# Three small moves in a one-core attention-value kernel: a first load cut at another place, score clipping behind two casts, and a block copy ahead of a cast

## What was changed

1. The two first loads, equal before, are cut otherwise: the first brings the k = 0 rows and W11's k = 0 part (768 columns, 384 KB), the second the rest: W21's k = 0 part, and the whole k = 1 half (1280 columns, 640 KB). Both casts of W21's parts on ScalarE now wait for the second load.
2. On ScalarE `clip_scores(1)` comes after the casts `hi(T2, 2)` and `hi(B22, 2)` and no longer ahead of them.
3. On ScalarE `copy_out21(3)` comes ahead of the cast `hi(B11, 5)` and no longer behind it.

```diff
+FIRST = ROWS + 256
...
-            for k in range(2):
-                sp.dma_start(work[1][:, k, :], first_t[k]).then_inc(first_loaded[k], 16)
+            for k, at in enumerate((slice(0, FIRST), slice(FIRST, 2 * HALF))):
+                sp.dma_start(work[1][:, 0:2, :].rearrange("p k n -> p (k n)")[:, at], first_t[:, at]).then_inc(
+                    first_loaded[k], 16)
...
             def first_w_part(form, k):
-                act.wait_ge(first_loaded[k], 16)
+                act.wait_ge(first_loaded[1], 16)
                 nc.scalar.copy(wv_hi[:, form, k, :], first_w[form][:, k, :]).then_inc(wv_hi_ready[form], 1)
...
             hi(B11, 3)
-            clip_scores(1)
             hi(T2, 2)
             hi(B22, 2)
+            clip_scores(1)
             hi(B21, 3)
...
             copy_b11(4)
+            copy_out21(3)
             hi(B11, 5)
-            copy_out21(3)
             hi(T2, 4)
...
-        "first_t": np.stack([np.concatenate([x_t[0, Q11, :, k * ROWS:(k + 1) * ROWS]]
+        "first_t": np.concatenate([np.concatenate([x_t[0, Q11, :, k * ROWS:(k + 1) * ROWS]]
                                             + [wv_blocks[:, n, k * 256:(k + 1) * 256] for n in (0, 2)], axis=1)
-                             for k in range(2)]),
+                             for k in range(2)], axis=1),
```

## The program it belongs to

```python
def reference(x, cond_1024, Wq, bq, Wk, bk, Wv, bv, Wo, bo):   # L0_cond_ names shortened
    q = cond_1024[:, None, :] @ Wq.T + bq                       # (2, 1, 512)
    k = x @ Wk.T + bk                                           # (2, 2048, 512)
    v = x @ Wv.T + bv
    q, k, v = (split into 16 heads of 32)
    scores = jnp.einsum('bhqd,bhkd->bhqk', q / jnp.sqrt(32), k)[:, :, 0, :]
    attn = jnp.clip(scores, 0.0, 1.0)
    context = attn[..., None] * v
    return x + (heads joined)(context) @ Wo.T + bo
```

## The kernel as it stood

| | before |
|---|---|
| time, median of 3 runs | 179.57 us (179.1 to 179.7) |
| the profiled execution: its own time | 178.98 us |
| its span in the profile | 177.2 us |
| TensorE (PE) busy | 172.3 us, 97% of the span |
| VectorE (DVE) busy | 158.2 us, 89% |
| ScalarE (ACT) busy | 109.9 us, 62% |
| share of PE in the chain that ended last | 90% |
| PE's waits, all of them | 0.8 us at the start, 0.6 us (bank_x L327), 0.5 us (bank_y L327, for ACT work L589) |
| granted TensorE clock | 1.0 of full speed throughout |

### One profiled run, no edit

The page is one execution under the profiler, slowest core; times in us unless marked ns, Lnnn a source line. Parts: engine busy times, 40 slices in busy tenths (PEclk is TensorE's granted clock), DMA queues, the critical chain, the costliest instruction groups (busy, mean ns, idle before and its releaser), DMA issues.

```text
span 177.2 us, 2441 instructions
## 1 busy us (share of the span) xinstructions
PE 172.3 (97%) x859; PEld 134.6 (76%) x859; DVE 158.2 (89%) x163; ACT 109.9 (62%) x150; POOL 10.7 (6%) x16
## 2 busy tenths in 40 slices
PE   8999999999999899999999899999999999999993
PEld 2786867787788688877887788876888888888883
DVE  0997499989998899999699699999999999999963
ACT  3739697974488856662469944774289744767300
POOL 0000000000000020220000010111000010111000
PEclk9999999999999999999999999999999999999999
DMA  6999940099800799997003927099304315277844
GB/s 213 367 369 414 415 167 0 0 265 404 374 0 0 210 405 350 242 186 124 0 0 85 359 118 118 4 142 149 66 0 102 111 13 105 19 114 122 214 185 179
DMA packets 7307, 29.72 MB, mean 168 GB/s; under 512 B 1088, under 2 KB 1472, under 8 KB 6976
## 3 DMA queue, kind: packets, MB, share of 16 engines
q1 hardware_dynamic: 5568, 23.29, 36.1%
q0 software_dynamic: 1728, 6.29, 21.1%
HBM read 19.61 MB, written 14.68 MB: 194 GB/s over the span
## 4 chain that ended last, share of the span: by engine, by line
PE 90%; issue 4%; DVE 2%; ACT 2%; ACTq 0%; DVEq 0%
PE bank_y L327 9%; PE bank_y L329 9%; PE bank_y L331 9%; PE bank_x L327 8%; PE bank_x L329 8%; PE bank_x L331 8%; PE bank_z L327 5%; PE bank_z L329 5%; PE bank_z L331 5%; PE bank_x L412 5%; PE score_bank L395 4%; PE bank_z L412 3%; PE bank_z L454 2%; PE bank_x L430 2%; PE bank_y L430 2%
## 5 line engine op out<-in xcount | busy, mean ns | idle before, releaser
L553 ACT CAST form_hi<-work 128x1024 fp32r<-128x1024 f32 x28 | 29.0, 1054 | 16.3 <-DVE work L812 5.6
L796 DVE TENSOR_TENSOR form_lo<-work,form_hi 128x1024 fp32r<-128x1024 f32 (+1 forms) x30 | 35.3, 1185 | 2.9 <-ACT form_hi L553 2.9
L589 ACT ACTIVATE work<-bank_y,const 128x512 f32<-128x512 f32 x30 | 20.0, 687 | 17.6 <-PE bank_y L331 17.6
L327 PE MATMUL bank_x<-form_hi,wo_hi 128*128 128x512 f32 x52 | 20.3, 391 | 0.6 <-issue 0.6
L589 ACT ACTIVATE work<-bank_x,const 128x512 f32<-128x512 f32 x24 | 15.8, 686 | 7.2 <-PE bank_x L331 7.1
L329 PE MATMUL bank_x<-form_lo,wo_hi 128*128 128x512 f32 x52 | 20.2, 389 | 0.0
L331 PE MATMUL bank_x<-form_hi,wo_lo 128*128 128x512 f32 x52 | 20.2, 389 | 0.0
L782 POOL DMA_DIRECT2D out_t<-work x12 | 10.5, 875 | 151.9 <-DVE work L823 142.6
L812 DVE SCALAR_TENSOR_TENSOR work<-relu,work 128x1024 f32<-128x1024 f32 x16 | 19.2, 1218 | 0.0
L327 PE MATMUL bank_y<-form_hi,wv_hi 128*128 128x512 f32 x48 | 19.0, 396 | 0.0
L796 DVE TENSOR_TENSOR form_lo<-x_home,form_hi 128x1024 fp32r<-128x1024 f32 x15 | 18.3, 1220 | 0.8 <-ACT form_hi L620 0.8
(11 more groups left out here) (133 smaller groups left out, 343.5 us busy)
## 6 DMA issues: line engine op xcount, KB each, us to landing
x_home<-x_t SPq DMA_DIRECT2D x16, 512.0 KB, 6.7
out_t<-x_t SPq DMA_DIRECT2D x12, 512.0 KB, 8.6
out_t<-work POOLq DMA_DIRECT2D x12, 512.0 KB, 5.1
relu<-relu SPq DMA_DIRECT2D x12, 128.0 KB, 2.3
work<-first_t SPq DMA_DIRECT2D x2, 512.0 KB, 3.8
work<-wq_t SPq DMA_DIRECT2D x2, 512.0 KB, 8.2
work<-wk_t SPq DMA_DIRECT2D x2, 512.0 KB, 11.4
work<-wo_t SPq DMA_DIRECT2D x1, 1024.0 KB, 15.3
```

The lines of the kernel that those rows point to most:

```text
L327: pe.matmul(bank[:, j, :], hi, form_hi[:, kind, k, :], start=k == 0 and not grows, stop=False, skip_group_check=grows)
L553: nc.scalar.copy(flat(form_hi, kind), raw(kind, phase)).then_inc(hi_ready[kind], 1)
L589: nc.scalar.activation(result_set(phase)[:, q, j * ROWS:(j + 1) * ROWS], of[:, j, :], ACT.Identity, bias=bias[:, tile:tile + 1], scale=sca ...
L796: return nc.vector.tensor_tensor(to, of, hi.bitcast(F32), ALU.subtract)
```

## Measured

The kernel needs nearly the same time, 0.36% less.

The changed kernel takes 178.75 us, the median of 22 runs, against 179.66 us in 22 runs of the kernel before. The ratio is 0.9964 with a 95% interval of 0.995 to 0.9978; of 179.66 us that is 0.65 us less (0.4 to 0.9). The two medians lie 0.91 us apart, just above the top of that interval: the runs of the changed kernel scatter upwards, from 178.55 to 180.59 us, and the ratio is taken from all of them.

A forecast was written before the change was run, and what follows sets the result against it. TensorE, busy for 97% of the span, was taken to bound the kernel. Savings of 0.1 us in the opening, 0.6 us near 59 us and 0.3 us near 97 us sum to 1.0 us, giving 178.6 us, range 177.8 to 179.5.

The forecast's parts named there:

- the second saving: Near 59 us: with T2's cast ahead of 1.94 us of clipping, VectorE loses its 0.63 us idle time; 0.6 us saved.
- The clipping: Near 59 us: T2's cast goes ahead of the clipping, 0.6 us saved; clipped scores come 2 us later, their use well behind.
- The copy: Near 97 us: moved ahead of a 1.05 us cast, it no longer holds TensorE; T2's low part leaves about 0.3 us.
- the condition for keeping the lead: Second half: the 1.0 us sum holds if VectorE, over 90% busy there, lets TensorE keep the lead.
- the strongest way to the other side: Opening and later: VectorE's fixed order returns every gain as new TensorE waits and adds some, about 180.2 us; slower had 0.06.
- The opening: Kernel start: a load with a quarter less data lands a few tenths sooner, the warm-up then holds the first product; 0.1 us.

## Review

### Why the prediction was right on the time, and where two of its steps missed

The prediction was 178.6 us (177.8 to 179.5), a gain of 1.0 us, as a sum of three savings of TensorE: 0.1 us in the opening, 0.6 us near 59 us, 0.3 us near 97 us. Measured were 178.75 us and a gain of 0.65 us (0.4 to 0.9). The main cause is the second saving alone: with only the clipping of set 1's scores moved behind the two casts (of T2 and B22, two of the seven block products) the kernel took 178.69 us against 179.56 us (ratio 0.995, 0.9933 to 0.9967), while the load cut alone (1.0017, 0.9996 to 1.0037) and the copy alone (0.999, 0.9973 to 1.0008) brought nothing that can be measured. Where traces are set against each other behind the opening, times are counted from the first block product of phase 1 on (it begins at 32.65 us before and at 32.95 us after), because the opening ends at a different time in each execution.

**The clipping: the mechanism right, the size a little too small.** The step said that TensorE's stand near 59 us was VectorE waiting for ScalarE's cast of T2, which sat behind 1.94 us of clipping, and that 0.6 us would be saved. In the trace after, T2's product begins 0.71 us earlier against the matmuls before it (at 26.42 us and not 27.13 us), and this lead is whole at the end (143.85 and not 144.55 us). The estimate took the 0.61 us that the trace gives as TensorE's wait. From the start of one matmul to the next it was 1.00 us where 0.23 us is the rule, a stand of 0.77 us: a listed wait begins only when the last matmul's drawn bar of 0.39 us has ended, so it is smaller than what is to be had. The delayed clipping cost nothing: VectorE's first use of the clipped scores comes some 14 us after it (74.83 us in the trace after, where the clipping ends at 60.21 us). The Trainium skill, "Perfetto Trace Analysis", section "Optimization Strategies", says that where the matmul engine is idle for other engines, those that block the critical path are the ones to work on; the trace near 59 us agrees, as an order change on ScalarE with not an instruction fewer brought 0.7 us.

**The copy: wrong.** The step said that T2's low part, which stayed where it was, would leave about 0.3 us of the 0.51 us. Nothing stayed. With the copy moved alone TensorE led by 0.64 us when B21's product of phase 4 began, by 0.53 us at T2's product 3 us later, by 0.12 us at T4's near 112 us, and was 0.03 us late near 117 us. So the step's look at T2's product was not what failed; it stopped there, and the lead went in the 17 us behind it. What took the lead back is VectorE: it waits 1.89 us for T2's cast, before and after, and from there the trace lists no idle time of it for over 20 us, so what it makes for TensorE, and for the copies that free TensorE's banks, came when it had come before. The copy had only changed places with another cast ahead of T2's, so T2's cast ended when it had ended. This was tested: with T2's cast put ahead of the cast of B11 as well, VectorE's chain began 0.95 us sooner, TensorE ran through all three places without a stand, and the start of the last matmul came 0.95 us earlier (139.73 and not 140.68 us), and the time fell to 178.13 us against 179.77 us (0.9908, 0.9882 to 0.9935). So the lead of 0.64 us that the copy gave was real, and it was lost to the order on ScalarE one cast further on. That this brought 0.95 us and not 0.64 us comes, but for 0.03 us, from stands that the kernel before had too: in it the 84 matmuls from B21's product of phase 4 to B21's of phase 5 took 19.35 us, with T2's cast first 19.07 us. Two orders were not run: T2's cast first with the copy where it was, and the copy that frees T4's bank ahead of the cast that it stands behind. The prediction had named the condition for keeping the lead ("if VectorE, over 90% busy in the second half, lets TensorE keep the lead") and yet counted 0.3 us. What it named as the strongest way to the other side, VectorE's fixed order giving the gains back as new waits, came true for the copy's gain and not for the clipping's.

**The opening: wrong in its sign in the traces, not seen in the time.** The step said that a load with a quarter less data lands some tenths sooner, of which the warm-up leaves 0.1 us. It counted TensorE's listed wait at the start among those that the change touches, but those 0.8 us lie ahead of the warm-up and are there after too. In three traced executions with the new cut the first cast began at 4.24 to 4.27 us, in five with the old cut at 3.92 to 4.12 us. The data came more slowly. Nor did the warm-up set the first product: it follows the first cast's start by 0.76 or 0.77 us in all eight traces (4.12 and 4.88 us before, 4.27 and 5.03 us after, 3.92 and 4.68 us with the copy alone), so a later load delays it in full. Between 1.6 and 3.6 us the transfers moved 188 to 198 GB/s with the new cut and 307 to 338 GB/s with the old one. Here are the trace before and the trace after, in that order (us, then busy us of PE, PEld, DVE, ACT, POOL, granted clock, share of the transfers' engines, GB/s):

```profile
1.60:3.60 2.00, 2.00 (x6) 0.72 (x5) 0.00 (x0) 0.42 (x1) 0.00 (x0) 1.00 0.93 307
3.60:5.60 2.00, 1.89 (x6) 0.81 (x5) 1.45 (x4) 1.08 (x3) 0.00 (x0) 1.00 1.01 391
```

```profile
1.60:3.60 2.00, 2.00 (x6) 0.74 (x5) 0.00 (x0) 0.42 (x1) 0.00 (x0) 1.00 0.76 190
3.60:5.60 2.00, 1.41 (x6) 0.67 (x5) 1.30 (x3) 0.62 (x1) 0.00 (x0) 1.00 0.99 375
```

The same loads are now read in rows of 3 KB and 5 KB out of rows of 8 KB, where each was one block of 4 KB rows before; which of these makes the first transfers slow was not tried. W21's cast, tied to the second load, also made TensorE stand: the step held it safe because its product wasn't due before 6.3 us, and the cast ended at 6.46 us in the trace after (a stand of 0.29 us), at 7.86 us in the one with the loads alone (1.29 us). In the third trace with the new cut no stand for it is listed; there the first matmuls came further apart (0.56 and 0.43 us, where they are 0.31 and 0.23 us apart before), so its product was due later. Yet in the times no cost is seen: the whole change and the same without the new cut have ratios of 0.9964 and 0.9965, and with T2's cast first 0.9902 with the new cut and 0.9908 with the old. The opening's end differs by more from one execution to the next: with the old cut the first block product began between 32.65 and 33.85 us in five traces. The new cut may still bring a longer run now and then: the whole change ran from 178.55 to 180.59 us in 22 runs, without the new cut from 178.60 to 179.22 us in 10, and the stand of 1.29 us is from the slowest of the 12 runs with the loads alone (180.69 us). With T2's cast first no such run is among five (177.72 to 178.24 us), so this stays open.

So two misses of about the same kind, 0.1 and 0.3 us counted that never came, were partly made good by the 0.1 us too little near 59 us, and the sum stayed in the range. That is luck in part: the range took in any gain from about 0.1 to 1.8 us, so that the time lay in it says little about the steps.

### What to carry to other kernels

A listed wait of the bounding engine can be worth nothing when the engine that feeds it next doesn't move with it, and a little more than its length when it does: follow the other engines' order from the wait on, and ask of each whether its next instruction starts earlier. Here a copy moved up by one place took away a stand of 0.67 us (from start to start, 0.90 us where 0.23 us is the rule) and nothing came of it, until the cast behind it moved up as well, which brought 0.95 us. Where the start of a kernel varies from one execution to the next, compare traces from a fixed instruction behind it: the whole change read 0.4 us by the spans of its two traces and 0.70 us from the first block product on.

### What the runs showed that had not been expected

- A smaller first load landed later: 384 KB in rows of 3 KB had its first reader begin at 4.24 to 4.27 us (three executions), 512 KB in rows of 4 KB at 3.92 to 4.12 us (five), with 188 to 198 GB/s against 307 to 338 GB/s between 1.6 and 3.6 us.
- The opening is not steady: with the same code up to there, the low x high matmul of phase 1's first block product began at 32.65, 33.15, 33.81, 33.26 and 33.85 us in five executions. What lies behind it repeats to about 0.1 us: 144.55, 144.57 and 144.59 us to the end in the three kernels without the clipping's move. The kernel before ran from 178.88 to 180.17 us in 27 runs, which is about the spread of the opening.
- In two of the eight traced executions the opening's first matmuls started 0.56 and 0.43 us apart (4.71, 5.27 and 5.70 us with both moves on ScalarE and the old loads; 5.03, 5.59 and 6.02 us with T2's cast first and the new loads), in the trace before 0.31 and 0.23 us apart (4.88, 5.19 and 5.42 us). The granted clock reads 1.00 between 3.6 and 5.6 us in all three; why they came so far apart is not shown.
